# Both tiles of a pair with a turned layer 2 in a graph network kernel

## The edit

Tile 2 of each pair gets the same turned layer 2 as tile 1: `layer2_turned` in place of `layer2` on TensorE, `hidden_turned` and `high_hidden` on ScalarE, `low_hidden` on VectorE, `xt` loads in place of GpSimd's `keep_x`, and an output that the host turns back. High and low parts of the hidden layer get buffers of their own for each tile. ScalarE's square root (`deviations`) moves behind the second half of the edges' ReLU, SyncE reads the first window's addresses of the step after next one step ahead, and VectorE's low parts of tile 2 lie on both sides of `low_nodes(1, j + 1)`.

```diff
@@ SyncE
+            def begins_of(r, j):
                 t = tile_no(r, j)
-                begins = [sp.value_load(table[0:1, k, t:t + 1], min_val=0, max_val=EP) for k in range(T)]
+                return [sp.value_load(table[0:1, k, t:t + 1], min_val=0, max_val=EP) for k in range(T)]
...
             def joint_step(e, j):
                 for r in (1, 2):
                     if j + 1 < NJ:
-                        load_window(r, j + 1)
+                        load_window(r, j + 1, ahead.get((r, j + 1)))
...
-                load_xt(j + 1, True)
+                for r in (1, 2):
+                    load_xt(r, j + 1, True)
                 for r in (1, 2):
                     if j + 3 < NJ:
                         load_x(r, j + 3)
+                if j + 2 < NJ:
+                    ahead[1, j + 2] = begins_of(1, j + 2)
                 store_rel(e, True)
                 store(1, j, True)
@@ GpSimd
-            def keep_x(r, j, fast):
-                pool.wait_ge(x_loaded[r][j % 3], 16 * (j // 3 + 1))
-                if j > 1:
-                    pool.wait_ge(results, node_turn(r, j - 2, fast) + 1)
-                nc.gpsimd.tensor_tensor(xb[r][j % 2][:, :, :], xin[r][j % 3][:, :, :],
-                                        b2[1][:, :].unsqueeze(1).to_broadcast([P, T, D]), ALU.add).then_inc(xb_set[r], 1)
@@ TensorE, joint_step
-                layer2(0, turn)
-                layer2_turned(j, turn + 1)
+                layer2(turn)
+                layer2_turned(1, j, turn + 1)
                 if j + 1 < NJ:
                     turn_nodes(2, j + 1)
                     sum_window(2, j + 1)
-                layer2(2, turn + 2)
+                layer2_turned(2, j, turn + 2)
@@ ScalarE, joint_step
+                hidden(turn, 1, before_edge(e, True))
                 deviations(e + 1, some(e + 1, EG), pair_of(e + 1))
-                hidden(0, turn, 1, before_edge(e, True))
                 if more:
                     normalise(2, j + 1, True, range(2, T))
-                hidden_turned(j, turn + 1, 0)
-                hidden_turned(j, turn + 1, 1)
-                high_hidden(j, turn + 1, 0, before_node(1, j, True))
-                hidden(2, turn + 2, 0, before_node(2, j, True))
-                high_hidden(j, turn + 1, 1, before_node(1, j, True))
-                hidden(2, turn + 2, 1, before_node(2, j, True))
+                hidden_turned(1, j, turn + 1, 0)
+                hidden_turned(1, j, turn + 1, 1)
+                high_hidden(1, j, turn + 1, 0, before_node(1, j, True))
+                hidden_turned(2, j, turn + 2, 0)
+                high_hidden(1, j, turn + 1, 1, before_node(1, j, True))
+                high_hidden(2, j, turn + 2, 0, before_node(2, j, True))
+                hidden_turned(2, j, turn + 2, 1)
                 if more:
                     high_nodes(1, j + 1, True)
+                high_hidden(2, j, turn + 2, 1, before_node(2, j, True))
                 if e + 1 < EG:
                     high_edges(e + 1)
@@ VectorE, joint_step
                 if more:
                     mark(1, j + 1)
-                low_hidden(j)
+                low_hidden(1, j)
+                low_hidden(2, j, range(0, 1))
                 if more:
                     low_nodes(1, j + 1)
+                low_hidden(2, j, range(1, C))
                 if e + 1 < EG:
                     low_edges(e + 1)
                 edge_results(e, True)
```

More of the change, by code:

```diff
@@ L32, in gnn_program @@
     EPS = 1e-5
-    LOADS = 16 * (3 + C)
+    LOADS = [16 * (3 + C), 16 * (2 + C)]
     FIRST = 3
@@ L61, in gnn_program @@
         b1 = [sb("b1e", [P, C]), sb("b1n", [P, C])]
-        b2 = [sb("b2e", [P, D]), sb("b2n", [P, D])]
+        b2 = sb("b2e", [P, D])
         w2hi = sb("w2n_hi", [P, C, D], F32R)
@@ L66, in gnn_program @@
         b2_turned = sb("b2_turned", [P, 1])
-        hid_hi = sb("hid_hi", [P, C, G], F32R)
-        hid_lo = sb("hid_lo", [P, C, G], F32R)
-        xt = [sb(f"xt{b}", [P, G]) for b in range(2)]
+        hid_hi = [None] + [sb(f"hid_hi{r}", [P, C, G], F32R) for r in (1, 2)]
+        hid_lo = [None] + [sb(f"hid_lo{r}", [P, C, G], F32R) for r in (1, 2)]
+        xt = [None] + [[sb(f"xt{r}{b}", [P, G]) for b in range(2)] for r in (1, 2)]
         ident = sb("ident", [P, P])
@@ L125, in gnn_program @@
         xin = [None] + [[sb(f"xin{r}{b}", [P, T, D]) for b in range(3)] for r in (1, 2)]
-        xb = [None] + [[sb(f"xb{r}{b}", [P, T, D]) for b in range(2)] for r in (1, 2)]
         win = [None] + [sb(f"win{r}", [P, T, ROW]) for r in (1, 2)]
         hot = [None] + [sb(f"hot{r}", [P, T, P], BF16) for r in (1, 2)]
-        res = [None] + [sb(f"res{r}", [P, T, D]) for r in (1, 2)]
+        res = [None] + [sb(f"res{r}", [P, G]) for r in (1, 2)]
         edge_ps = [ps(f"edge_ps{s}", [P, G]) for s in range(2)]
@@ L180, in gnn_program @@
         x_loaded = [None] + [[sem(f"x_loaded{r}{b}") for b in range(3)] for r in (1, 2)]
-        xb_set = [None] + [sem(f"xb_set{r}") for r in (1, 2)]
         stored = [None] + [sem(f"stored{r}") for r in (1, 2)]
@@ L185, in gnn_program @@
         hid_set = sem("hid_set")
-        hid_hi_set = sem("hid_hi_set")
-        hid_lo_set = sem("hid_lo_set")
+        hid_hi_set = [None] + [sem(f"hid_hi_set{r}") for r in (1, 2)]
+        hid_lo_set = [None] + [sem(f"hid_lo_set{r}") for r in (1, 2)]
         w2hi_set = sem("w2hi_set")
@@ L190, in gnn_program @@
         b2_loaded = sem("b2_loaded")
-        xt_loaded = [sem(f"xt_loaded{b}") for b in range(2)]
+        xt_loaded = [None] + [[sem(f"xt_loaded{r}{b}") for b in range(2)] for r in (1, 2)]
         l2_done = sem("l2_done")
@@ L283, in load_weights @@
                 sp.dma_start(w2[n][:, :, :], weight2.rearrange("(c p) n -> p c n", p=P)).then_inc(loaded[n], 16)
-                sp.dma_start(b2[n][:, :], bias2.unsqueeze(0).to_broadcast([P, D])).then_inc(loaded[n], 16)
+                if n == 0:
+                    sp.dma_start(b2[:, :], bias2.unsqueeze(0).to_broadcast([P, D])).then_inc(loaded[n], 16)
             def load_ea(e):
@@ L292, in load_x, with load_xt @@
                 wait(sp, normed[r], (j - 2) * T)
-                if r == 2:
-                    wait(sp, xb_set[r], j - 2)
                 sp.dma_start(xin[r][j % 3][:, :, :], tile_of(x_tiles, tile_no(r, j))).then_inc(x_loaded[r][j % 3], 16)
-            def load_xt(j, fast):
+            def load_xt(r, j, fast):
                 if j > 1:
-                    sp.wait_ge(results, node_turn(1, j - 2, fast) + 1)
-                sp.dma_start(xt[j % 2][:, :], x_turned[j * P:(j + 1) * P, :]).then_inc(xt_loaded[j % 2], 16)
+                    sp.wait_ge(results, node_turn(r, j - 2, fast) + 1)
+                t = tile_no(r, j)
+                sp.dma_start(xt[r][j % 2][:, :], x_turned[t * P:(t + 1) * P, :]).then_inc(xt_loaded[r][j % 2], 16)
             def store_rel(e, fast):
@@ L309, in rel_wait, with load_window @@
                 wait(sp, rel_stored[1], 16 * (groups // 2))
-            def load_window(r, j):
+            def begins_of(r, j):
                 t = tile_no(r, j)
-                begins = [sp.value_load(table[0:1, k, t:t + 1], min_val=0, max_val=EP) for k in range(T)]
+                return [sp.value_load(table[0:1, k, t:t + 1], min_val=0, max_val=EP) for k in range(T)]
+            def load_window(r, j, begins=None):
+                begins = begins or begins_of(r, j)
                 wait(sp, win_used[r], j)
@@ L335, in store @@
                 sp.wait_ge(results, node_turn(r, j, fast) + 1)
-                sp.dma_start(tile_of(out, tile_no(r, j)), res[r][:, :, :]).then_inc(stored[r], 16)
+                t = tile_no(r, j)
+                sp.dma_start(out[t * P:(t + 1) * P, :], res[r][:, :]).then_inc(stored[r], 16)
             sp.dma_start(src_all[:, :], src_cols).then_inc(idx_loaded, 16)
@@ L352, in _ @@
             sp.dma_start(b2_turned[:, :], ea_b2.unsqueeze(1)).then_inc(b2_loaded, 16)
-            load_xt(0, True)
+            for r in (1, 2):
+                load_xt(r, 0, True)
             def edge_step(e, last, fast):
@@ L366, in enter @@
                     load_windows(2, 0)
+            ahead = {}
             def joint_step(e, j):
@@ L385, in pair_step @@
                     if j + 1 < NJ:
-                        (load_window if fast else load_windows)(r, j + 1)
+                        if fast:
+                            load_window(r, j + 1, ahead.get((r, j + 1)))
+                        else:
+                            load_windows(r, j + 1)
                 if j > 0:
                     store(2, j - 1, fast)
-                if j + 1 < NJ:
-                    load_xt(j + 1, fast)
+                for r in (1, 2):
+                    if j + 1 < NJ:
+                        load_xt(r, j + 1, fast)
                 for r in (1, 2):
@@ L467, in enter @@
             def enter(fast):
-                pool.wait_ge(loaded[1], LOADS)
+                pass
             def joint_step(e, j):
@@ L473, in joint_step @@
```

(86 more changed lines are left out.)

2 lines of the change are left out of this document (1 added, 1 removed).

## What the kernel has to compute

```python
h = jnp.maximum(_layernorm(x, axis=-1), 0.0)
rel_inputs = jnp.concatenate([h[src], h[dst], edge_attr_128], axis=-1)
rel_effects = relu(rel_inputs @ re_w1 + re_b1) @ re_w2 + re_b2      # 384 -> 256 -> 128
agg_effects = jax.ops.segment_sum(rel_effects, dst, num_segments=50000)
effect_inputs = jnp.concatenate([h, agg_effects], axis=-1)
x = x + relu(effect_inputs @ ea_w1 + ea_b1) @ ea_w2 + ea_b2          # 256 -> 256 -> 128
```

## The kernel as it stood

| | |
|---|---|
| time, median of 3 runs | 935.4 us (934.75 to 936.45) |
| profiled execution's own time | 934.8 us |
| its span | 933.0 us |
| PE (TensorE matmul) busy | 900.9 us, 97% |
| DVE (VectorE) busy | 797.0 us, 85% |
| ACT (ScalarE) busy | 648.4 us, 70% |
| POOL (GpSimd) busy | 526.0 us, 56% |
| granted TensorE clock, mean | 0.994 |
| PE's share of the chain that ended last | 91% |
| DVE's share of it | 5% |

### Its profile

The page is one execution under the profiler, slowest core; times in us unless marked ns, Lnnn a source line. Parts: engine busy times, 40 slices in busy tenths (PEclk is TensorE's granted clock), DMA queues, the critical chain, the costliest instruction groups (busy, mean ns, idle before and its releaser), DMA issues.

```text
span 933.0 us, 20316 instructions
## 1 busy us (share of the span) xinstructions
PE 900.9 (97%) x5960; PEld 779.8 (84%) x5960; DVE 797.0 (85%) x2255; ACT 648.4 (70%) x1278; POOL 526.0 (56%) x551
## 2 busy tenths in 40 slices
PE   4879999999999999999999999999999999999987
PEld 4668888888888888888888888888888888888876
DVE  6878899899889889989988998998998898899763
ACT  1457777767777777776777777777677677777754
POOL 7756646655655664665665566466566556645110
PEclk9979999999999999999999999999999999999999
DMA  7244665565666566566556556655655655655442
GB/s 216 73 141 125 192 191 178 177 207 171 177 206 189 168 194 193 174 180 203 173 177 211 181 169 190 201 172 176 205 175 178 209 179 169 202 194 167 143 141 92
DMA packets 121302, 164.67 MB, mean 176 GB/s; under 512 B 18912, under 2 KB 71008, under 8 KB 121184
## 3 DMA queue, kind: packets, MB, share of 16 engines
q1 hardware_dynamic: 108640, 137.58, 46.9%
q0 software_dynamic: 12544, 25.72, 10.2%
HBM read 117.76 MB, written 45.46 MB: 175 GB/s over the span
## 4 chain that ended last, share of the span: by engine, by line
PE 91%; DVE 5%; ACT 1%; SPq 1%; issue 1%; DMA 0%; DVEq 0%; ACTq 0%
PE l_ps L548 33%; PE l_ps L563 18%; PE l_ps L553 16%; PE agg_ps L513 7%; PE edge_ps L496 5%; PE node_ps L504 4%; PE l_ps L572 2%; PE l_ps L573 2%; PE l_ps L576 2%; DVE h L842 1%; PE node_ps L488 1%; DVE st L801 1%; SPq L313 0%; DVE lo L849 0%; DVE st L806 0%
## 5 line engine op out<-in xcount | busy, mean ns | idle before, releaser
L410 POOL DMA_INDIRECT gath<-in_x,src_all x196 | 204.4, 1043 | 52.6 <-issue 46.5
L410 POOL DMA_INDIRECT gath<-in_x,dst_all x196 | 192.1, 980 | 59.7 <-issue 59.7
L433 POOL TENSOR_TENSOR ea_lo<-ea_in,ea_hi 128x512 fp32r<-128x512 f32 x45 | 58.3, 1296 | 223.6 <-DVE lo L860 223.6
L704 ACT ACTIVATE h<-xin,shift,rs 128x128 f32<-128x128 f32 x392 | 165.2, 485 | 0.0
L548 PE MATMUL l_ps<-hi,w1n_hi 128*128 128x512 f32 x392 | 155.2, 396 | 0.8 <-ACT hid L690 0.8
L548 PE MATMUL l_ps<-hi,w1n_lo 128*128 128x512 f32 x392 | 154.9, 395 | 0.0
L553 PE MATMUL l_ps<-lo,w1n_hi 128*128 128x512 f32 x392 | 123.2, 395 | 0.0
L842 DVE TENSOR_SCALAR h<-gath,rs,shift 128x128 f32<-128x128 f32 x392 | 105.7, 347 | 2.0 <-DVE shift L833 0.3
L873 DVE TENSOR_TENSOR hid_lo<-hid,hid_hi 128x512 fp32r<-128x512 f32 x98 | 68.2, 701 | 39.3 <-ACT hid_hi L696 38.4
L563 PE MATMUL l_ps<-w2e,hid 128*128 128x128 f32 x784 | 95.9, 275 | 2.3 <-ACT hid L685 2.3
L563 PE MATMUL l_ps<-w2n,hid 128*128 128x128 f32 x784 | 98.1, 278 | 0.0
(11 more groups left out here) (110 smaller groups left out, 1971.0 us busy)
## 6 DMA issues: line engine op xcount, KB each, us to landing
win<-rel_rows SPq DMA_DIRECT2D x392, 98.0 KB
xin<-in_x_tiles SPq DMA_DIRECT2D x98, 256.0 KB, 5.4
out<-res SPq DMA_DIRECT2D x98, 256.0 KB, 3.3
rel_rows<-rel_row SPq DMA_DIRECT2D x49, 392.0 KB, 2.4
ea_in<-in_ea_t SPq DMA_DIRECT2D x49, 256.0 KB, 3.6
xt<-in_x_turned SPq DMA_DIRECT2D x49, 256.0 KB, 4.7
gath<-in_x,src_all POOLq DMA_INDIRECT x196, 4.6
gath<-in_x,dst_all POOLq DMA_INDIRECT x196, 4.6
```

The source lines that it names most:

```text
L410: nc.gpsimd.indirect_dma_start(gath[b][:, s, k, :], None, x, bass.IndirectOffsetOnAxis(ap=idx[:, e * T + k:e * T + k + 1], axis=0)).then_i ...
L704: last = nc.scalar.activation(h[r][:, k, :], xin[r][j % 3][:, k, :], ACT.Identity, bias=shift[j % 2][:, b:b + 1], scale=rs[j % 2][:, b:b + 1])
```

## Expected

The prediction took TensorE to bound the joint steps before, and the loop over ScalarE and VectorE after: 935.4 + 4.6 - 1.3 is 938.7 us, taken as 938, range 923 to 945 us.

## Timing with the edit

New time over old: 1.0103, so slower.

The kernel takes 945.8 us (median of 4 runs, 944.3 to 947.2) against 935.9 us before. The ratio is 1.0103, 95% interval 1.0091 to 1.0115: slower by 1.0%.

What follows compares the result with a forecast made beforehand.

Steps and rivals of the forecast that it cites:

- TensorE bounds the joint steps, and the turned layer 2 saves it 0.44 us: Joint steps, tile 2: six 512-column passes (1.40 us) replace sixteen matmuls (1.84 us) on gapless TensorE, 0.44 us less per pair.
- The marks come some 0.65 us later, and TensorE stalls for 0.5 to 0.6 us: Joint steps, second window: marks start at about 512.7 instead of 512.05, so TensorE's weight load stalls 0.5 to 0.6 us.
- The loop closes in 18.0 us: Joint steps: the loop from layer 1 over ScalarE and VectorE to TensorE takes 18.0 us instead of 17.9, adding 4.6 us.
- The three last pairs give back 1.3 us at most: Last three pairs, without edges, at the kernel's end: they give back at most 1.3 us.
- The other side, 924 us by a shorter stall at the marks: Joint steps: ScalarE/VectorE work packs 0.3 us tighter, stall 0.2 us, each step keeps 0.24 us; faster by over 0.2%: 0.34.

## Afterwards

### Why the prediction was wrong

The main cause of the measured outcome is the order of ScalarE's and VectorE's lists in the last three steps, the pair steps, which do a pair of node tiles and no edges. There the change put tile 2's high and low parts ahead of the work that TensorE waits for. With those two lists reordered, all the work of the change kept, and nothing else touched, the kernel took 935.9 us, 0.9992 of the time before (0.9980 to 1.0004), against 945.8 us. With the plain layer 2 put back in these three steps alone it took 937.0 us; with it put back in the 46 joint steps alone, which do a group of edges and a pair each, it still took 942.7 us.

- **TensorE bounds the joint steps, and the turned layer 2 saves it 0.44 us.** The first half held for the kernel before. The saving was a little smaller: the six passes took 1.45 us behind the window's sums (516.41 to 517.86), not 1.40, where sixteen matmuls took 1.84 us. The 0.05 us is the first pass, which takes 0.29 us there also where no stall stands ahead of it.
- **The marks come some 0.65 us later, and TensorE stalls for 0.5 to 0.6 us.** Right in the mechanism, and close in size. The marks started 4.49 us after the end of the step's layer 1 before (507.56 to 512.05), and 5.06 us after (509.69 to 514.75), 0.57 us later; the weight load behind them stood still for 0.48 us.
- **The loop closes in 18.0 us.** Right: 17.97 us. The joint steps from first to last cost 2.3 us more by the trace, where 4.6 us was forecast; the term was half as large, as 17.92 to 17.97 was rounded up to a tenth.
- **The three last pairs give back 1.3 us at most.** This step failed. It counted TensorE's saving there and looked at no list of ScalarE or VectorE, though TensorE waits for them in these steps: the trace of before already had a wait of 2.19 us for the marks at 903.80, and another of 1.27 us at 916.93. From layer 1 of the last joint step to the end, the kernel took 58.9 us before and 67.1 us after, 8.2 us more in place of 1.3 less. ScalarE's two copies of tile 2 stood ahead of the next nodes' high parts, and VectorE's two low parts ahead of the marks; TensorE waited 0.98 + 2.48 us in the first pair step and 1.19 + 2.48 us in the second. With the two lists reordered this part took 57.6 us, just 1.3 us less than before, but that doesn't bear the term out: with the plain layer 2 back in the pair steps it took 57.6 us too. In both VectorE no longer waited 1.00 us for a window's transfer, as it did before at 902.97.
- **Nothing was said of the clock.** While each of the two 2.48 us waits still ran, the granted clock fell from 2.4 to 1.2 GHz, and stayed there from just before 907 to just before 914 us and from just before 924 to about 931 us. The same matmuls took 7.78 and 6.08 us, against 5.11 and 3.69 us in the kernel with the two lists reordered, whose waits were 1.39 and 1.27 us and whose clock stayed full: 5.1 us of the longer end. The waits themselves make up another 4.3 us. The Trainium skill, "TensorE: Matmul & The Clock Gate", section "What's actually happening", names these two levels and ties the lower one to an idle TensorE. The trace agrees: the array stood still at both falls, each time in the second of two waits with only 0.63 us of matmuls between them.
- **The other side, 924 us by a shorter stall at the marks.** The stall could be made shorter, but the time hardly came back. With the marks ahead of the second low part in the joint steps, the wait for them went from 0.48 to 0.19 us, and the step from 17.97 to 17.89 us only: TensorE then also waited 0.39 us per step for ScalarE's ReLU, which stood behind a square root that waited for VectorE. With 448 of 512 columns of one operation left out on VectorE, the wait for the ReLU went and the step was 17.67 us; on ScalarE instead, the wait for the marks went and it was 17.63 us. Without any wait it would be 17.53 us, the 17.92 of before less the 0.39 us saved. So what the change saved on TensorE was lost to waits for lists on which it had put two operations more each, of 0.62 to 0.69 us apiece. The Trainium skill, "Perfetto Trace Analysis", section "Optimizing Scalar/DVE Operations", says that engines which aren't saturated can still make bubbles on others, and advises smaller instructions there. These runs agree with the first half, with ScalarE at 77% busy; narrower operations were tried only by leaving work out, and none that was split.

What stays open: whether ScalarE's order or VectorE's did more in the pair steps, since both were changed together, and why the window's transfer was in time there. The 0.75 us by which the joint steps begin later is within what the kernels differ by at that point (65.69 to 67.35 us) and was not followed up. Nor was the reordering of the pair steps tried together with the marks first. The added loads of turned rows (about 13 MB, from 164.67 to 177.42 MB) cost nothing that shows by themselves: with them kept and the plain layer 2 back in the joint steps, each took 17.93 us, against 17.92 before.

### What to carry to other kernels

When work is added to engines off the critical path, walk through every stage in which the changed helper is called; here that includes the three steps at the end: there the balance differs, and an order that is harmless in the long stage can stand in front of the operation that TensorE waits for. Try putting what the busiest engine waits for first in each engine's list, and parts that it needs later behind, and look where the wait goes: the move gave back all of the loss in the pair steps and 0.08 us per step in the joint ones. A busy share of 77% does not say that an engine has room: less work on it shortened the step as much as less work on the one at 94%. And a TensorE wait can cost more than twice its length when the clock falls with it: 4.3 us of waits came with 5.1 us of half clock.

### What was not expected of the hardware

In the changed kernel two waits of TensorE of 2.48 us, each shortly behind one of about 1 us, came with stretches at 1.2 GHz that cost 2.67 and 2.39 us more. A wait of 2.19 us in the kernel before came with none; the last wait ahead of it was one of 0.53 us, almost 5 us earlier. Nor did any of the waits of 1.39 us and less in the reordered kernel come with one. The length of the 2.48 us wait alone is not what sets off the fall, since the clock fell while it still ran: just before 924 us, when it had lasted about 0.9 us and would last 1.6 us more.

When the clock falls shifts from kernel to kernel. In the changed one the twelve matmuls right behind the wait already took 1.44 us. With the plain layer 2 in the joint steps they took 0.83 us behind the first such wait, and the clock read 0.81 over 906 to 908 us and 0.50 from 908 to 910 us, so it fell about 1 us after the wait's end at 906.25; the second time it was at half before 921 us, over 1.7 us ahead of the wait's end at 922.76.
